# Edges sorted by pairs of node tiles; node rows gathered by one-hot matmuls on three-part bf16 rows

### Which function is being tuned?

```python
h = relu(layernorm(x)); x = x + sage(h)          # two rounds: segment_sum(h[src], dst) / deg, two small matmuls
h = relu(layernorm(x))                           # relation layer, 8 relations
h1 = relu(einsum('ni,rij->nrj', h, weight1) + bias1); h2 = einsum('nrj,rjo->nro', h1, weight2)
x = x + relu(segment_sum(h2[src, edge_type] * edge_weight1, dst) + bias2)
h = relu(layernorm(x))                           # gated layer: sums over src
gate = silu(edge_attr @ W1.T + b1) @ W2.T + b2 + sum(emb[z[src]] * (emb[z[dst]] @ adaptW.T))
mj = node_vec[dst]; cw = where(dist < 6, 0.5 * (cos(pi * dist / 6) + 1), 0)
agg = segment_sum(gate * h[dst] * cw * mj, src) / segment_sum(mj, src)
x = x + layernorm(h + agg) * gamma + beta
h = relu(layernorm(x))                           # softmax layer over edge_weight1, by dst
a = exp(e - segment_max(e, dst)[dst]); a = a / segment_sum(a, dst)[dst]
out = x + elu(segment_sum(h[src] * a, dst))
```

### Which lines change?

The edges are sorted by the pair (tile of dst, tile of src) into blocks of 64, and two blocks of one dst tile make a chunk. With the padding there are 1,134 chunks: 63 turns of 6 units of 3 chunks, so 378 units in a pass. The sorted array of 145,152 rows of 224 bytes is first filled with empty rows. Node rows are split into three bf16 parts (147 columns). A gather is now a matmul of a transposed bf16 one-hot with the node tile that the block names; the sums are bf16 matmuls as well, with two column pieces of an accumulator 98 wide. The two rounds of the sage layer use `neighbour_sums`; the gated and the softmax layer use `weighted_sums`, where the gathered parts are joined, scaled and split again by VectorE, GpSimd and ScalarE. Sums over src need no second order, so `send_pass` and `source_pass` go. Indirect DMA stays in the sort and in the relation sums, which gather from a table of 8 rows a node; the relation sums also compute each edge's final gate and maximum.

```diff
+BLK = 64
+Q = P // BLK
+BLK_BITS = 6
+Q_BITS = 1
+UN = 3
+HALF = 3 * UN
+TURN = 2 * HALF
+CHUNK_BOUND = ((E + TILES * TILES * (BLK - 1)) // BLK + TILES * (Q - 1)) // Q
+TURNS = -(-CHUNK_BOUND // TURN)
+SLOTS = TURNS * TURN
+UNITS = SLOTS // UN
+WIDE = 3 * F1
+PITCH = 2 * F1
...
+def split3(dve, steps, value, parts, width, rest):
+
+    hi, mi, lo = (parts[:, :, n * width:n * width + value.shape[2]] for n in range(3))
+    steps.done(dve.tensor_copy(hi, value))
+    steps.done(dve.tensor_tensor(rest, value, hi, ALU.subtract))
+    steps.done(dve.tensor_copy(mi, rest))
+    steps.done(dve.tensor_tensor(lo, rest, mi, ALU.subtract))
...
+def count_phase(nc, s, d):
...
+                fill = d.sorted1[0:ROWS, :].rearrange("(t p k) w -> p t (k w)", p=P, k=HALF)
+                turns = ROWS // (P * HALF)
+                source = mid(s.sentinel[:, :, :].rearrange("p k w -> p (k w)"), turns // 9)
+                for n in range(9):
+                    sp.dma_start(fill[:, n * (turns // 9):(n + 1) * (turns // 9), :], source).then_inc(s_fill, 16)
+                sp.wait_ge(s_fill, 9 * 16)
...
+                for b in range(CHUNKS // BATCH):
+                    pe.wait_ge(s_hot, b + 1)
+                    for k in range(b * BATCH, (b + 1) * BATCH):
+                        last = pe.matmul(n_ps[0:TILES, 0:TILES], s.hot[:, k, 0:TILES], s.hot[:, k, TILES:2 * TILES],
+                                         start=False, stop=k == CHUNKS - 1, skip_group_check=True)
+                last.then_inc(s_n, 1)
...
+def sort_phase(nc, s, d):
...
+                def ranks(g, h):
+                    pe.wait_ge(s_hot_t, g + 2)
+                    pe.wait_ge(s_ranked, g + 1)
+                    for u in range(U):
+                        c = slice(u * P, (u + 1) * P)
+                        last = pe.matmul(dot_ps[:, u, :], hot_t[h][:, c], hot_t[h][:, c], start=True, stop=True)
+                    last.then_inc(s_dot, 1)
+                    pe.wait_ge(s_seen, g + 2)
+                    pe.wait_ge(s_picked, g + 1)
+                    for u in range(U):
+                        c = slice(u * P, (u + 1) * P)
+                        last = pe.matmul(pick_ps[:, u, 0:2 * TILES].rearrange("p (n t) -> p n t", n=2),
+                                         hot_t[h][0:TILES, c], seen[h][:, :, u, :], start=True, stop=True)
+                    last.then_inc(s_pick, 1)
...
+                def places(g, i, h, steps):
+                    dve.wait_ge(s_dot, g + 1)
+                    for u in range(U):
+                        last = dve.scalar_tensor_tensor(same[:, u, :], dot_ps[:, u, :], 1.5, s.before[:, :], ALU.is_ge, ALU.mult,
+                                                        accum_out=rank[:, u:u + 1])
+                    last.then_inc(s_ranked, 1)
+                    dve.wait_ge(s_pick, g + 2)
+                    picks = pick_ps[:, :, 0:2 * TILES].rearrange("p u (n t) -> p u n t", n=2)
+                    chosen = s.hot[:, bass.ds(g * U, U), TILES:2 * TILES].unsqueeze(2).broadcast_to([P, U, 2, TILES])
+                    dve.tensor_tensor(picked[:, :, :].rearrange("p u (n t) -> p u n t", n=2), picks, chosen, ALU.mult).then_inc(s_picked, 1)
+                    dve.wait_ge(s_picked, g + 2)
+                    dve.wait_ge(s_ranked, g + 2)
+                    steps.done(dve.tensor_reduce(base[:, :], picked[:, :, :], AX_X, ALU.add))
+                    steps.done(dve.tensor_tensor(base[:, :], base[:, :], rank[:, :], ALU.add))
+                    dve.wait_ge(s_sent[h], i * (16 * U) + 16)
+                    dve.tensor_tensor(at[h][:, :], base[:, :], s.padpos[:, bass.ds(g * U, U)], ALU.add)
+                    dve.tensor_copy(edge[h][:, :, F:EDGE], s.meta[:, bass.ds(g * U, U), :])
+                    dve.wait_ge(s_gate, g + 1)
+                    dve.tensor_copy(edge[h][:, :, 0:F], g_ps[:, 0:U * F].rearrange("p (u f) -> p u f", f=F)).then_inc(s_gated, 1)
...
+def keys_phase(nc, s, d):
...
+        fields = d.sorted1[0:ROWS, :].rearrange("(k p) w -> p k w", p=P)[:, :, F:EDGE]
+        with nc.Block() as block:
+            @block.sync
+            def _(sp):
+                for g in range(0, SEGS, 2):
+                    sp.dma_start(s.edge[:, g * SEG:(g + 1) * SEG, :], fields[:, g * SEG:(g + 1) * SEG, :]).then_inc(s_in[g], 16)
...
+def block_regs(s, pe, table, unit, slot, most):
+
+    regs = s.block_regs[slot * UN * Q:(slot + 1) * UN * Q]
+    pe.reg_load(regs, table[0:1, bass.ds(unit * REGS, UN * Q)])
+    return [pe.snap(r, min_val=0, max_val=most) for r in regs]
...
+def neighbour_sums(nc, s, d, name):
...
+                def gather(i, ahead, u):
+                    b, h = u % 3, u // 3
+                    tiles = block_regs(s, pe, s.tabs[0], i * 6 + (ahead * 6 + u), u % 2, TILES - 1)
+                    if b == 0:
+                        pe.wait_ge(s_hot_t, i * 2 + (ahead * 2 + h + 3))
+                    pe.wait_ge(s_msg, i * 6 + (ahead * 6 + u + 1))
+                    for c in range(UN):
+                        for q in range(Q):
+                            last = pe.matmul(rows[b][:, c * WIDE:(c + 1) * WIDE], hot_t[h][q][:, b * UN + c, :],
+                                             s.xp[:, bass.ds(tiles[c * Q + q], 1), :], start=q == 0, stop=q == Q - 1)
+                    last.then_inc(s_rows, 1)
+
+                def add(i, u):
+                    b, h = u % 3, u // 3
+                    places = chunk_regs(s, pe, s.tabs[0], i * 6 + u, u % 2, PLACE_MAX)
+                    if b == 0:
+                        pe.wait_ge(s_hot_d, i * 2 + (h + 1))
+                    pe.wait_ge(s_msg, i * 6 + (u + 4))
+                    for c in range(UN):
+                        pe.matmul(acc[:, bass.ds(places[c], PITCH)], hot_d[h][:, b * UN + c, :], msg[b][:, c, 0:PITCH],
+                                  start=False, stop=False, skip_group_check=True)
+                        last = pe.matmul(acc[:, bass.ds(places[c] + F1, F1)], hot_d[h][:, b * UN + c, :], msg[b][:, c, PITCH:WIDE],
+                                         start=False, stop=False, skip_group_check=True)
+                    last.then_inc(s_added, 1)
...
+                with act.Fori(0, TURNS) as i:
+                    for u in range(6):
+                        b = u % 3
+                        act.wait_ge(s_rows, i * 6 + (u + 7))
+                        act.wait_ge(s_added, i * 6 + (u + 4))
+                        act.copy(msg[b][:, :, :], rows[b][:, 0:UN * WIDE].rearrange("p (c w) -> p c w", w=WIDE)).then_inc(s_msg, 1)
...
+                with dve.Fori(0, TURNS) as i:
+                    for h in range(2):
+                        dve.wait_ge(s_keys[h], i * 16 + 16)
+                        dve.wait_ge(s_rows, i * 6 + (h * 3 + 3))
+                        for q in range(Q):
+                            last = dve.tensor_scalar(block_of(hot_t[h][q][:, :, :], q), block_of(chunked(keys[h]), q), s.lane[:, 0:1], None, ALU.is_equal)
+                        last.then_inc(s_hot_t, 1)
+                        dve.wait_ge(s_added, i * 6 + (h * 3 + 3))
+                        for c in range(HALF):
+                            last = dve.tensor_scalar(hot_d[h][:, c, :], s.iota_b[:, :], s.edge[:, bass.ds(i * TURN + (h * HALF + c), 1), LANE_D],
+                                                     None, ALU.is_equal)
+                        last.then_inc(s_hot_d, 1)
...
+def weighted_sums(nc, s, d, name, gated):
...
+                def add(i, back, u):
+                    b, h = u % 3, u // 3
+                    unit = i * 6 + (u - back * 6)
+                    places = block_regs(s, pe, table, unit, u % 2, PLACE_MAX) if gated else chunk_regs(s, pe, table, unit, u % 2, PLACE_MAX)
+                    if b == 0:
+                        pe.wait_ge(s_hot_e, i * 2 + (h + 1 - back * 2))
+                    pe.wait_ge(s_msg, i * 6 + (u + 7 - back * 6))
+                    for c in range(UN):
+                        for q in range(Q + 1 - PARTS):
+                            place = places[c * Q + q] if gated else places[c]
+                            pe.matmul(acc[:, bass.ds(place, PITCH)], hot_e[h][q][:, b * UN + c, :], msg[u][:, c, 0:PITCH],
+                                      start=False, stop=False, skip_group_check=True)
+                            last = pe.matmul(acc[:, bass.ds(place + F1, F1)], hot_e[h][q][:, b * UN + c, :], msg[u][:, c, PITCH:WIDE],
+                                             start=False, stop=False, skip_group_check=True)
+                    last.then_inc(s_added, 1)
...
+                def turn(i, first):
+                    for u in range(6):
+                        b = u % 3
+                        act.wait_ge(s_rows, i * 6 + (u + 7))
+                        act.wait_ge(s_msg, i * 6 + (u + 1))
+                        act.copy(low[u][:, :, :], part(b, 2)).then_inc(s_low, 1)
+                        if not (first and u < 1):
+                            highest(i, u - 1)
```

(192 more changed lines are left out.)

1448 lines of the change are left out of this document (733 added, 715 removed).

### Where does the old version spend its time?

How to read it: one execution, slowest core, us unless ns; L and a number is a source line. 1 busy time by engine, 2 the same in 40 slices (tenths; PEclk the granted TensorE clock), 3 DMA queues, 4 the chain that set the end, 5 groups by cost and what they waited for, 6 DMA issues and landing times. The chain is left out here.

```text
span 7438.7 us, 88433 instructions
## 1 busy us (share of the span) xinstructions
PE 4601.8 (62%) x19203; PEld 3842.5 (52%) x19204; DVE 3163.0 (43%) x9715; ACT 881.8 (12%) x2244; POOL 4963.1 (67%) x5040
## 2 busy tenths in 40 slices
PE   0598888455555777777666666645445489333333
PEld 0355554344444677777466666644444389333333
DVE  7400000455554566666266666643333345322222
ACT  0233333000000111111100000011111100000000
POOL 1377777777776677777177777767777700577776
PEclk9999999999999999999955555555555555555555
DMA  3011111421112111112111111121111122121112
GB/s 41 24 39 38 39 38 36 52 40 39 39 39 33 39 37 38 38 38 37 44 19 18 18 18 18 18 34 40 40 40 40 38 61 60 36 39 39 39 39 37
DMA packets 495035, 271.55 MB, mean 37 GB/s; under 512 B 390664, under 2 KB 447651, under 8 KB 494756
## 3 DMA queue, kind: packets, MB, share of 16 engines
q0 software_dynamic: 161232, 191.56, 13.3%
q1 hardware_dynamic: 330320, 78.10, 5.5%
q10 hardware_dynamic: 3460, 1.63, 0.1%
HBM read 213.18 MB, written 57.75 MB: 36 GB/s over the span
## 5 line engine op out<-in xcount | busy, mean ns | idle before, releaser
L741 POOL DMA_INDIRECT sum_rows<-table,sum_stage x2496 | 2425.6, 972 | 1233.0 <-issue 681.4
L874 PE MATMUL sum_acc<-sum_scaled,sum_onehot 128*128 128x48 f32 (+1 forms) x3328 | 805.6, 417 | 1004.8 <-DVE sum_scaled L785 1004.8
L874 PEld LDWEIGHTS sum_acc<-sum_scaled,sum_onehot 128*128 128x128 f32 x3328 | 740.6, 327 | 1098.2 <-issue 1098.2
L874 PE MATMUL sum_acc<-sum_rows,sum_onehot 128*128 128x49 f32 x3328 | 804.2, 416 | 639.2 <-DMA sum_rows<-table,sum_stage 639.0
L874 PEld LDWEIGHTS sum_acc<-sum_rows,sum_onehot 128*128 128x128 f32 x3328 | 742.5, 328 | 763.1 <-issue 762.7
L741 POOL DMA_INDIRECT sum_rows<-table_r,sum_stage x832 | 881.8, 1060 | 350.9 <-issue 252.4
L955 POOL DMA_INDIRECT sorted<-send_msg,send_stage x832 | 808.9, 972 | 259.2 <-issue 258.6
L626 POOL DMA_INDIRECT sorted<-edge,at x816 | 783.5, 960 | 275.9 <-issue 256.3
L756 DVE TENSOR_SCALAR sum_onehot<-iota,edge 128x128 f32<-128x128 f32 x3328 | 757.3, 309 | 148.2 <-DVE rank_count L357 33.3
L709 ACT CAST sum_stage<-edge 128x4 int32 (+1 forms) x832 | 162.5, 197 | 3585.3 <-PE sum_acc L874 3477.6
L1002 PE MATMUL send_h<-h,send_turned 128*128 x1664 | 403.1, 417 | 162.2 <-ACT send_turned L928 162.2
(11 more groups left out here) (271 smaller groups left out, 5313.3 us busy)
## 6 DMA issues: line engine op xcount, KB each, us to landing
sum_rows<-table,sum_stage POOLq DMA_INDIRECT x2496
source_msg<-sorted SPq DMA_DIRECT2D x52, 416.0 KB, 3.4
send_gate<-sorted SPq DMA_DIRECT2D x208, 96.0 KB, 2.2
attr<-in_edge_attr_dram SPq DMA_DIRECT2D x100, 160.0 KB
sum_rows<-table_r,sum_stage POOLq DMA_INDIRECT x832
sorted<-send_msg,send_stage POOLq DMA_INDIRECT x832
sorted<-edge,at POOLq DMA_INDIRECT x816
table_r<-rel_out SPq DMA_DIRECT2D x25, 192.0 KB
```

The costliest lines, as they stand in the source:

```text
L741: pool.indirect_dma_start(rows[h][:, u, :], None, table, bass.IndirectOffsetOnAxis(ap=stage[h][:, u:u + 1], axis=0)).then_inc(s_rows[h], 16)
L874: last = pe.matmul(acc[:, bass.ds(tiles[u], 1), 0:used], onehot[h][:, u, :], scaled[h][:, u, 0:used], start=False, stop=False, skip_group_ ...
```

### How fast was the old version?

| | |
|---|---|
| time, median of 3 runs | 7437.76 us (7436.32 to 7440.26) |
| span of the profiled execution | 7438.7 us |
| GpSimd busy | 4963.1 us (67%) |
| TensorE matmul / weight load busy | 4601.8 us (62%) / 3842.5 us (52%) |
| VectorE busy | 3163.0 us (43%) |
| ScalarE busy | 881.8 us (12%) |
| DMA packets under 512 B | 390664 of 495035 |
| DMA bytes | 271.55 MB, mean 37 GB/s |

### What was predicted before the run?

The prediction took indirect DMA to bound the kernel nearly throughout. It summed 7438 - 4190 - 355 + 413 + 150 + 2990 = 6446 and said 6400 us, range 5700 to 7250.

### What happened to the run time?

Change in run time: +39.7%.

| | before | after |
|---|---|---|
| time, median | 7438.22 us | 10395.04 us (10391.61 to 10397.09, 4 runs) |
| span of the profiled execution | 7438.7 us | 10393.4 us |
| indirect DMAs issued by GpSimd | 5026 | 1950 |

The ratio is 1.397, with a 95% interval of 1.395 to 1.399: the changed kernel is 2957 us slower. The page of the kernel after: span, busy us and share of each engine, GpSimd's busy tenths and the granted clock in 40 slices.

A forecast was written before the change was run, and what follows sets the result against it.

The forecast's parts named there:

- Four indirect passes at 1.26 us a chunk go: Edge passes: the change removes four of six indirect DMA passes, 832 chunks each at 1.26 us, 4190 us.
- the read-back: Pass that reads messages back on TensorE: its 1664 f32 matmuls at 213 ns go, 355 us.
- The sort keeps its pace: Sort: it keeps its 816 scatters and their pace, 1.27 us a chunk.
- Filling and reading the sorted array: Before the passes: filling 32.5 MB at 197 GB/s and reading edge fields ahead add about 150 us, an estimate.
- The relation sums grow by 413 us: Relation sums: from 832 to 1134 chunks at 1.37 us, +413 us.
- The matmul passes: Four added passes of 378 units: neighbour 1.6 us a unit, weighted about 2.2 and 2.5 with waits; 2990 us together.
- The 130 ns: Neighbour unit: price put on each of its 12 bf16 matmuls, from the 213 ns of f32; 1.6 us a unit.
- The way to the other side: Matmul passes: five engines in order, register loads before matmuls; 3.6 us a unit, 5440 us, total 8900; slower: chance 0.12.

### Why was the prediction wrong?

The main cause of the slowdown is the loading of tile numbers into TensorE's registers. Each unit of three chunks needs two such loads, one of six words and one of three, and in the trace of the four passes no matmul begins while one runs, but for 4 of the 3024 loads. Because an entry of the table is 36 bytes, three of four six-word loads don't begin on 16 bytes; they take 1467 ns where the fourth takes 827. The two loads took 2.08 of the 4.45 us of a unit in a neighbour pass. With the registers loaded once before each of the four matmul passes, and nothing else changed (so the sums go to wrong nodes), the kernel took 6934.71 us in place of 10395.04, less than the 7433.31 us of a run of the kernel before beside it. With all work kept and the table entries widened so that each load begins on 16 bytes it took 8473.69 us, and with these tables moved by one word 12159.29 us.

The steps of the forecast of 6400 us one by one:

- *Four indirect passes at 1.26 us a chunk go, 4190 us, and the read-back, 355 us.* Right: these stages had lasted 1071, 1105, 1082 and 1055 us between their barriers, 4313 us, and 363 us.
- *The sort keeps its pace.* Right: 1072 us for 1067, still one indirect DMA in about 1.27 us.
- *Filling and reading the sorted array add about 150 us.* Too much: setup, counting, filling and reading take 102 + 95 + 100 us, against 263 us of setup and ranking before, so 34 us more.
- *The relation sums grow by 413 us, to 1134 chunks at 1.37 us.* Too little: they grew by 685 us, from 1149 to 1834. Their load of 18 words takes about 1.6 us in one group and about 4.5 us in the next, and with aligned tables the pass took 1661 us: there the first 768 chunks cost 1.34 us each, as forecast. The rest lies in its last part, below.
- *The matmul passes cost 1.6 us a unit in the two neighbour passes, 2.2 in the softmax and 2.5 in the gated pass, 2990 us together.* This is the step that failed. They cost 4.45, 4.45, 4.47 and 4.84 us, 6886 us together, 3896 us more than the forecast had. The sum counted what the engines do and put the register loads, which it named only as a risk, at nothing; by their own records they took 3151 us in these passes. With the registers loaded once the four passes took 776, 776, 775 and 1106 us, 3433 us together, and the whole time lay within the forecast range of 5700 to 7250 us. The prices of the engines were not what was wrong: a bf16 matmul followed the one before in about 124 ns where 130 were put, a one-hot took VectorE 175 ns (busy time by count) for 217, an operation of 147 elements 304 ns for 300. The 130 ns were partly luck: they were derived from the f32 matmul alone, but in the softmax pass with places fixed in the program, at the same clock of 0.50, the additions, which are half the matmuls, started 65 ns apart by the median, and 124 ns apart in the same pass with the registers loaded once, so that the arithmetic of register addresses held them there. The six matmuls of a gather started 122 and 124 ns apart.
- *The way to the other side: each unit passes through five engines in order, with register loads before its matmuls, at 3.6 us a unit.* Half right, and too mild: 4.45 to 4.84 us. The loads were it; the five engines were not, for the neighbour passes, with one engine between gather and addition, took 1682 us and the softmax pass, with three, 1691.

The price could have been read before. The trace of the kernel before has the loads under their source line: 334 ns for four words and 1106 ns for sixteen. Even at the price of aligned words, two loads a unit are 756 loads a pass; the kernel before made 208 in a pass, about 69 us of the 1071 of its first neighbour sum.

What stays open: in the relation sums 852 indirect DMAs took 1294 us, 1.52 us each, and the last 282 took 540 us, 1.91 us each, with the DMA share up from 0.55 to 0.78 and the moved GB/s down from 135 to 108. By the program the chunks that no edge fills stand last, and all 128 indices of such a chunk name the same row of the table; how many there are was not counted, and that this is the cause was not tried. With places fixed in the program, so that neither loads nor address arithmetic are left, the kernel took 5903.79 us, but the gated pass still took 1100 us; what limits it then was not tried either.

### What carries over to other kernels?

Where a matmul's address comes from a register, count the loads of registers as time of that engine, with the time that the trace shows for such a load under its source line (here 2.08 of the 4.45 us of a unit), and lay the table out so that each load begins on 16 bytes and takes a multiple of four words (here 0.93 us a unit for 2.08). When an engine's idle time ends by "issue", look at the records of register operations at its lines before blaming the hand-over: here loads of 1.49 and 0.78 us lay in gaps of 2.00 and 1.14 us. The new passes lost a limit of 1.26 us a chunk and cost 1.48 us a chunk even so (4.45 us a unit of three), so price every engine's register operations in the new form too, not only its busy time.

### What did the hardware show that was not expected?

The time of a load into TensorE's registers, by words and by where it begins (medians; 3, 6 and 18 words in the changed kernel, 16 in the kernel before, 4, 8 and 24 with the aligned tables and, where they begin elsewhere, with these moved by one word):

| words | begins on 16 bytes | else |
|---|---|---|
| 3 | 771 ns | 771 ns |
| 4 | 334 ns | 1001 ns |
| 6 | 827 ns | 1467 ns |
| 8 | 592 ns | 1935 ns |
| 16 | 1106 ns | |
| 18 | about 1590 ns | about 4500 ns |
| 24 | 1620 ns | 5890 ns |

The rows fit, within 4%, some 75 ns and then, in a load that begins on 16 bytes, about 257 ns for each whole group of four words and about 240 ns for each word left over; in a load that begins elsewhere every word costs about 240 ns (an estimate from these rows). So padding six words to eight makes the load faster, 592 ns for 827 or 1467. Why it matters where a load begins, no run shows.

TensorE's granted clock was 0.50 in all four matmul passes of the changed kernel, busy 675 of 1682 us in a neighbour pass, and still 0.50 with the registers loaded once, busy 674 of 776 us. With places fixed it was 0.98 in the neighbour passes, busy 255 of 279 us, and 0.50 in the softmax pass, busy 484 of 742. The kernel before had 1.00 in its first neighbour sum, busy 592 of 1071 us, and 0.50 in its softmax sum, busy 405 of 1055. What made the difference was not tried. The half clock was not what slowed the passes: at 0.50 a neighbour pass took 1682 us with the loads in each unit and 776 without. Address arithmetic has a price of its own: at 0.50 a unit of twelve matmuls took 1.85 us with addresses from registers already loaded and 1.12 us with fixed ones (single units of the two traces; the whole softmax pass took 775 and 742 us).
